# Routed results read at once in 112 and 9 partitions, scaled on ScalarE and GpSimd and summed on TensorE; all shared chunks ahead of the tiles

### Which function is being tuned?

```python
gate_probs = jax.nn.softmax(x @ gate_w.T, axis=-1)
top_v, top_i = jax.lax.top_k(gate_probs, TOP_K)          # TOP_K = 4
top_v = jax.nn.softmax(top_v, axis=-1)
combine = jnp.einsum('tk,tke->te', top_v, jax.nn.one_hot(top_i, E, dtype=x.dtype))
routed = jnp.zeros_like(x)
for e in range(E):                                       # E = 16
    routed = routed + combine[:, e:e + 1] * _mlp(x, re_w1[e], re_b1[e], re_w2[e], re_b2[e])
shared = jnp.zeros_like(x)
for j in range(SHARED):                                  # SHARED = 2
    shared = shared + _mlp(x, se_w1[j], se_b1[j], se_w2[j], se_b2[j])
return (routed + shared / SHARED).reshape(b, s, h)       # added to h outside
```

### What does the change do?

The results are read with two DMAs for each chunk of four sequences, one over partitions 0 to 111 (`LOW` = 121 // 16 * 16 = 112) and one over the other 9, all sixteen issued without a wait between them, into `back`, which now lies over the routed weights (`w_all`) and has room for all 32 sequences. GpSimd scales pick 1 in place, ScalarE picks 2 and 3, and TensorE sums the three with the bias product in PSUM, by matmuls with the identity. VectorE scales and adds pick 0, and then adds the PSUM sums. The gate weights are transposed for all chunks into one buffer, in the space of `hg_t`. The output is stored in the same two groups of partitions. `PRE` is 8: all shared chunks run ahead of the tiles. The diff, without the declarations of semaphores:

```diff
@@ -55,7 +55,7 @@
     WE = F + FB + FB * C
     U = 16
     R = 8
-    PRE = 6
+    PRE = 8
     GS = 8
     CAP = N + TS
     NULL_AT = E * CAP
...
@@ -64,6 +64,7 @@
     FIRST_G = 8
     EARLY = 26
     IN_LOOP = 3
+    LOW = S // 16 * 16
     MAGIC = 12582912.0
     BN_EPS = LN_EPS = 1e-5
     ATT_EPS = 1e-6
...
@@ -156,7 +157,7 @@
         gate_v = sb("gate_v", [S, K, B])
         comb = sb("comb", [S, B, EX])
         comb_b = sb("comb_b", [S, 2, CB, QR])
-        comb_t = sb("comb_t", [P, 2, S])
+        comb_t = h_flat[:, 0:NCH * S].rearrange("p (c s) -> p c s", c=NCH)
         act_t = sb("act_t", [P, 2, FB, CW])
         total = sb("total", [S, E])
         tiles_of = sb("tiles_of", [S, E])
...
@@ -178,7 +179,7 @@
         xg_ids = xg[:, :, :].bitcast(mybir.dt.uint32)
         yg = pad_v[:, 0:R * C].rearrange("p (n c) -> p n c", n=R)
 
-        back = w_flat[0:S, 0:8 * K * C].rearrange("s (n b k c) -> s n b k c", n=4, b=2, k=K)
+        back = w_all[:, :, :].rearrange("p e w -> p (e w)")[0:S, 0:B * K * C].rearrange("s (b k c) -> s b k c", b=B, k=K)
         ordered = nc.dram_tensor("ordered", [NULL_AT + SPARE * TS, C + 1], F32, kind="Internal").ap()
 
         results = nc.dram_tensor("results", [K * N + 2 * SPARE * TS, C], F32, kind="Internal").ap()
...
@@ -416,24 +418,18 @@
                 sp.wait_ge(yg_out[r], 16 * ((NT - r + R - 1) // R))
             items_y = results[0:K * N, :].rearrange("(b s k) c -> s b k c", s=S, k=K)
 
-            def fetch(m, r):
-
-                after(sp, routed_added, 2 * m - 6)
-                sp.dma_start(back[:, r, :, :, :], items_y[:, bass.ds(2 * m, 2), :, :]).then_inc(back_in[r], 16)
-
-            for m in range(4):
-                fetch(m, m)
-            with sp.Fori(4, B // 2 - 3, 4) as m:
-                for u in range(4):
-                    fetch(m + u, u)
-
-
-            with sp.Fori(0, NCH) as c:
-                sp.wait_ge(b2_added, c + 1)
-                sp.wait_ge(shared_sb, c + 1)
-                sp.dma_start(out.rearrange("b t c -> t b c")[:, bass.ts(c, CB), :],
-                             y_all[:, bass.ts(c, CB), :]).then_inc(stored, 16)
-            sp.wait_ge(stored, 16 * NCH)
+            halves = ((0, LOW), (LOW, S))
+            for c in range(NCH):
+                seqs = slice(c * CB, (c + 1) * CB)
+                for lo, hi in halves:
+                    sp.dma_start(back[lo:hi, seqs, :, :], items_y[lo:hi, seqs, :, :]).then_inc(back_in[c], 16)
+
+            for c in range(NCH):
+                seqs = slice(c * CB, (c + 1) * CB)
+                sp.wait_ge(y_done, c + 1)
+                for lo, hi in halves:
+                    sp.dma_start(out.rearrange("b t c -> t b c")[lo:hi, seqs, :], y_all[lo:hi, seqs, :]).then_inc(stored, 16)
+            sp.wait_ge(stored, 16 * 2 * NCH)
 
         W_ALL = 16 * (E // 4 * (1 + FB) + 3)
 
...
@@ -499,6 +495,12 @@
 
             for t in range(NT):
                 save(t)
+
+            for c in range(NCH):
+                pool.wait_ge(back_in[c], 32)
+                for b in range(c * CB, (c + 1) * CB):
+                    sc = nc.gpsimd.tensor_scalar(back[:, b, 1, :], back[:, b, 1, :], gate_v[:, 1, b:b + 1], None, ALU.mult)
+                sc.then_inc(scaled_pool, 1)
 
         @block.tensor
         def _(pe):
...
@@ -758,36 +760,27 @@
 
             pe.wait_ge(yg_sb, NT)
 
-            def turn_weights(m):
+            for m in range(NCH // 2):
                 pe.wait_ge(cb_sb, m + 1)
-                after(pe, cbt_sb, m, 10 ** 6)
                 for p in range(2):
-                    mm = nc.tensor.transpose(ps[:, 3, p * S:(p + 1) * S],
+                    mm = nc.tensor.transpose(ps[:, 2 + m // 2, (m % 2 * 2 + p) * S:(m % 2 * 2 + p + 1) * S],
                                              comb_b[:, p, :, :].rearrange("s b e -> s (b e)"), ident_s)
                 mm.then_inc(cbt_psum, 1)
 
-            def biases(m):
-                pe.wait_ge(cbt_sb, m + 1)
-                pe.wait_ge(b2_in, 16 * 2 * CB)
-                after(pe, b2_added, 2 * m, 10 ** 6)
-                for p in range(2):
-                    nc.tensor.matmul(ps[0:S, 6 + p, 0:CB * C], comb_t[:, p, :],
-                                     b2_sb[:, :, :].rearrange("p n c -> p (n c)"),
-                                     start=True, stop=True).then_inc(b2_psum, 1)
-
-            def up_two(c, n):
-                after(pe, f1_sb, c * (SH * FB) + n - 1, 10 ** 6)
-                nc.tensor.matmul(ps[:, n % 2, 0:CW], w1_sb[:, n // FB, n % FB * P:(n % FB + 1) * P],
-                                 xt_all[:, c * CB:(c + 1) * CB, :], start=True, stop=True).then_inc(f1_psum, 1)
-
-            for m in range(NCH // 2):
-                turn_weights(m)
-                if PRE + m < NCH:
-                    for n in range(SH * FB):
-                        up_two(PRE + m, n)
-                biases(m)
-                if PRE + m < NCH:
-                    down(PRE + m)
+            pe.wait_ge(b2_in, 16 * 2 * CB)
+            for c in range(NCH):
+                sums = ps[0:S, 4 + c % 4, 0:CB * C]
+                pe.wait_ge(cbt_sb, c // 4 + 1)
+                after(pe, y_done, c - 3)
+                nc.tensor.matmul(sums, comb_t[:, c, :], b2_sb[:, :, :].rearrange("p n c -> p (n c)"),
+                                 start=True, stop=False)
+                for k in range(1, K):
+                    if k == 1:
+                        pe.wait_ge(scaled_pool, c + 1)
+                    else:
+                        pe.wait_ge(scaled_act, c * (K - 2) + k - 1)
+                    mm = nc.tensor.matmul(sums, ident_s, back[:, c * CB:(c + 1) * CB, k, :], start=False, stop=(k == K - 1))
+                mm.then_inc(sums_psum, 1)
 
         @block.scalar
         def _(act):
...
@@ -930,14 +923,17 @@
 
             slots_of_tiles(act, slot)
 
-            for m in range(NCH // 2):
-                act.wait_ge(cbt_psum, m + 1)
-                after(act, b2_psum, 2 * m, 10 ** 6)
-                nc.scalar.copy(comb_t[:, :, :].rearrange("p n s -> p (n s)"), ps[:, 3, 0:2 * S]).then_inc(cbt_sb, 1)
-                if PRE + m < NCH:
-                    after(act, f2_psum, PRE + m, 10 ** 6)
-                    for n in range(SH * FB):
-                        gelu(PRE + m, n // FB, n % FB, 2)
+            act.wait_ge(down_psum, NT)
+            for h in range(2):
+                act.wait_ge(cbt_psum, 2 * h + 2)
+                nc.scalar.copy(comb_t[:, 4 * h:4 * h + 4, :].rearrange("p n s -> p (n s)"),
+                               ps[:, 2 + h, 0:4 * S]).then_inc(cbt_sb, 1)
+            for c in range(NCH):
+                act.wait_ge(back_in[c], 32)
+                for k in range(2, K):
+                    for b in range(c * CB, (c + 1) * CB):
+                        sc = nc.scalar.activation(back[:, b, k, :], back[:, b, k, :], ACT.Copy, scale=gate_v[:, k, b:b + 1])
+                    sc.then_inc(scaled_act, 1)
 
         @block.vector
         def _(dve):
...
@@ -1260,43 +1256,25 @@
             slots_of_tiles(dve, slot)
 
 
-            def combine(b, r, half):
-                for k in range(K):
-                    ins = v.scalar_tensor_tensor(y_all[:, b, :], back[:, r, half, k, :], gate_v[:, k, bass.ds(b, 1)],
-                                                 y_all[:, b, :], ALU.mult, ALU.add)
-                    if k < K - 1:
-                        ins.then_inc(part, 1)
-                        dve.wait_ge(part, b * (K - 1) + (k + 1))
-                    else:
-                        ins.then_inc(routed_added, 1)
-
-
             def turn_in(m):
                 after(dve, cbt_psum, m, 10 ** 6)
                 for p in range(2):
-                    cp = v.tensor_copy(comb_b[:, p, :, 0:EX], comb[:, bass.ds(8 * m + CB * p, CB), :])
+                    cp = v.tensor_copy(comb_b[:, p, :, 0:EX], comb[:, 8 * m + CB * p:8 * m + CB * p + CB, :])
                 cp.then_inc(cb_sb, 1)
 
-            def part_of_tail(m, last):
-                if not last:
-                    turn_in(m + 1)
-                dve.wait_ge(shared_sb, min(2 * m + 2, NCH))
-                for u in range(8):
-                    if u % 2 == 0:
-                        dve.wait_ge(back_in[u // 2], 16 * m + 16)
-                    combine(8 * m + u, u // 2, u % 2)
-                dve.wait_ge(routed_added, 8 * m + 8)
-                for p in range(2):
-                    dve.wait_ge(b2_psum, 2 * m + p + 1)
-                    seqs = y_all[:, bass.ds(8 * m + CB * p, CB), :].rearrange("s b c -> s (b c)")
-                    v.tensor_tensor(seqs, ps[0:S, 6 + p, 0:CB * C], seqs, ALU.add).then_inc(b2_added, 1)
-                if PRE + m < NCH:
-                    add_shared(PRE + m)
-
-            for m in range(B // 8):
-                if m == 0:
-                    turn_in(0)
-                part_of_tail(m, m == B // 8 - 1)
+            for m in range(NCH // 2):
+                turn_in(m)
+
+            dve.wait_ge(shared_sb, NCH)
```

(18 more changed lines are left out.)

### What did one profiled run look like?

How to read it: one execution, slowest core, us unless ns; L and a number is a source line. 1 busy time by engine, 2 the same in 40 slices (tenths; PEclk the granted TensorE clock), 3 DMA queues, 4 the chain that set the end, 5 groups by cost and what they waited for, 6 DMA issues and landing times.

```text
span 720.4 us, 17639 instructions
## 1 busy us (share of the span) xinstructions
PE 605.4 (84%) x4722; PEld 497.2 (69%) x4723; DVE 368.8 (51%) x1255; ACT 367.4 (51%) x1178; POOL 321.5 (45%) x372
## 2 busy tenths in 40 slices
PE   3679999999987999950099999999999999999932
PEld 1457777777754678640089999999999999995620
DVE  1636878888866553200034444444444444442997
ACT  2638888888872453410045555555555555554300
POOL 1042222216877787777624444444444444442000
PEclk9659999999995999985579999999999999999975
DMA  8970000001111231111132222222222222213755
GB/s 188 331 223 1 3 3 1 3 2 28 38 46 47 66 72 46 42 47 45 42 75 74 65 64 59 66 58 67 63 59 65 61 64 61 61 34 90 179 153 149
DMA packets 53584, 51.14 MB, mean 71 GB/s; under 512 B 11000, under 2 KB 43097, under 8 KB 53481
## 3 DMA queue, kind: packets, MB, share of 16 engines
q1 hardware_dynamic: 42738, 33.26, 18.2%
q0 software_dynamic: 10496, 16.95, 7.8%
q10 hardware_dynamic: 279, 0.07, 0.1%
HBM read 31.34 MB, written 21.00 MB: 73 GB/s over the span
## 4 chain that ended last, share of the span: by engine, by line
PE 57%; POOL 21%; issue 8%; DVE 8%; DMA 3%; ACT 1%; SPq 1%; DVEq 0%; POOLq 0%; ACTq 0%
PE ps L750 20%; POOL ordered L478 19%; PE ps L739 17%; DVE y_all L1265 6%; PE ps L730 2%; PE ps L645 2%; PE ps L629 2%; PE ps L602 2%; DMA w_flat<-xT 2%; PE ps L664 1%; PE ps L610 1%; PE ps L671 1%; PE ps L591 1%; PE ps L583 1%; PE ps L635 1%
## 5 line engine op out<-in xcount | busy, mean ns | idle before, releaser
L927 ACT ACTIVATE hg_t<-ps,w_flat 128x128 f32<-128x128 f32 x544 | 155.2, 368 | 188.7 <-PE ps L739 185.5
L497 POOL DMA_INDIRECT results<-pad_v,xg x136 | 135.3, 995 | 163.5 <-DVE pad_v L1258 160.7
L750 PE MATMUL ps<-w_all,hg_t 128*128 x1088 | 153.1, 284 | 11.8 <-issue 8.7
L478 POOL DMA_INDIRECT ordered<-store,slot_u x128 | 136.5, 1066 | 40.0 <-issue 30.3
L750 PEld LDWEIGHTS ps<-w_all,hg_t 128*128 128x128 f32 x1088 | 132.6, 192 | 25.5 <-issue 25.0
L739 PE MATMUL ps<-w_flat 128*128 128x128 f32 x1088 | 145.9, 278 | 0.0
L739 PEld LDWEIGHTS ps<-w_flat 128*128 128x128 f32 x1088 | 133.9, 194 | 0.3
L1240 DVE COPY w_flat<-w_all 128x516 f32 x136 | 59.9, 441 | 72.7 <-issue 72.7
L1258 DVE COPY pad_v<-ps 128x128 f32<-128x128 f32 x136 | 39.7, 292 | 93.7 <-PE ps L750 93.5
L730 PE MATMUL ps<-wide_sb,xg 128*128 128x128 f32 x136 | 37.8, 278 | 45.2 <-issue 44.5
L458 POOL TENSOR_SCALAR xln<-y_all,mean,rstd 121x128 f32<-121x128 f32 x32 | 25.4, 794 | 112.2 <-PE ps L652 75.4
(11 more groups left out here) (177 smaller groups left out, 752.2 us busy)
## 6 DMA issues: line engine op xcount, KB each, us to landing
xg<-ordered SPq DMA_DIRECT2D x136, 64.5 KB, 1.8
w_flat<-results SPq DMA_DIRECT2D x16, 484.0 KB
w_all<-re_w SPq DMA_DIRECT2D x4, 1024.0 KB, 8.3
w_all<-re_w SPq DMA_DIRECT2D x16, 256.0 KB, 7.1
results<-pad_v,xg POOLq DMA_INDIRECT x136, 2.3
ordered<-store,slot_u POOLq DMA_INDIRECT x128, 2.6
y<-y_all SPq DMA_DIRECT2D x8, 242.0 KB
w_flat<-xT SPq DMA_DIRECT2D x6, 187.5 KB
```

What stands on the lines that cost most here:

```text
L478: pool.indirect_dma_start(ordered, bass.IndirectOffsetOnAxis(ap=slot_u[:, k, b:b + 1], axis=0), x2_rows[:, b, :], None).then_inc(sorted_in ...
L497: pool.indirect_dma_start(results, bass.IndirectOffsetOnAxis(ap=xg_ids[:, t % U, C:C + 1], axis=0), yg[:, t % R, :], None).then_inc(yg_out ...
L750: mm = nc.tensor.matmul(ps[:, 4 + r % 2, 0:C], hg_t[:, r % 4, fb, :], w_all[:, e, at:at + C], start=(fb == 0), stop=(fb == FB - 1))
L927: g = nc.scalar.activation(hg_t[:, q % 4, fb, :], ps[:, 2 + q % 2, fb * TS:(fb + 1) * TS], ACT.Gelu, bias=w_t[:, q % 4, F + fb:F + fb + 1])
```

### What were the times without the change?

| what | value |
|---|---|
| median of the timed runs | 722.15 us |
| profiled execution, its own time | 722.25 us |
| its span in the trace | 720.4 us |
| busy: TensorE, VectorE, ScalarE, GpSimd | 84%, 51%, 51%, 45% of the span |
| VectorE, scale and add of the tail (L1265) | 128 instructions, 42.5 us, 350 ns each |
| VectorE, add of the bias sums (L1292) | 8 instructions, 5.1 us, 685 ns each |
| reads of `results` in the tail | 16 DMAs of 484 KB |
| stores of the output | 8 DMAs of 242 KB |

### Did it help?

New time over old: 0.9746, so faster.

The changed kernel took 704.05 us (median, 703.73 to 704.54), beside 721.99 for the kernel before, timed with it: a ratio of 0.9746, 95% interval 0.9732 to 0.9760. The profiled execution spans 702.5 us, where the one before spanned 720.4.

A forecast was written before the change was run, and what follows sets the result against it. Reads at 250 GB/s were to bound the tail, other engines needing less per chunk: 658.2 + 2 latency + 32 reads + 5 last chunk + 4.7 store + 1 queueing, about 703; predicted 704.5 us, range 699 to 713.

The forecast's parts named there:

- Two things limit it together: In the tail, 658.2 to 715.7 us: VectorE's four dependent scale-and-add instructions per sequence, and reads at 172 GB/s, limit together.
- The rate of the reads: Tail reads: 112 partitions put all sixteen DMA engines to work instead of eleven, 172 to 250 GB/s.
- When the chunks land: Tail reads from 658.2 us: 2 us latency, then 7.93 MB in about 32 us, 4 us per chunk of four sequences.
- What the engines need for a chunk: Tail, per chunk: ScalarE 3.0 us, GpSimd 3.2, VectorE about 2.2, TensorE 3.6 at full clock or 7.1 at half.
- TensorE's clock: In the tail: fallen during the wait for the first chunk, lags over one or two chunks, then catches up.
- The rival: TensorE stays at half clock in the tail, 8 x 7.1 = 57 us from 668, time 732 us; slower given 0.05.
- The last chunk: After the reads: 5 us, from ScalarE 3.0, matmul 0.9 and addition 0.7.
- The store: End of the tail: 4.7 us for the last store, plus 1 for stores queued behind reads.
- The sum: Tail terms added from 658.2 us: end at about 703, 17.5 less than 720.4.
- The shared chunks ahead of the tiles: Before the tiles: two shared chunks move into 40 us where TensorE idles during GpSimd's ordered-row writes, free.

### Why was the prediction right, and which of its terms were off?

The prediction was 704.5 us (699 to 713); the kernel took 704.05, against 721.99 before.

**The main cause of the outcome is that two limits of nearly equal height were lifted together: the rate at which the results are read (about 5.8 us for a chunk of four sequences), and VectorE's chain of four dependent scale-and-add instructions for each sequence (about 6.4 us a chunk).** Undoing either alone takes most of the gain back: with the changed kernel's reads put back to one DMA over 121 partitions it took 718.4 us; with all four picks put back on VectorE, 719.4; with both put back, 721.9. Starting from the last, the faster reads alone bring 2.5 us, the spread scaling alone 3.5, and both together 17.8. These kernels were timed in three groups, in which the kernel before took 721.05, 721.6 and 722.0, and the 3.5 is the least certain, as the ten runs with the reads put back lie from 714.6 to 724.6; the changed kernel's four runs, 703.7 to 704.5, are far from all of them. The kernel with both put back kept the rest of the change (room for all 32 sequences in `back`, all reads issued at once, the new stores, the shared chunks ahead) and was not faster than the kernel before, so the rest brings nothing by itself. Whether the two lifts need the larger room too was not tested. The prediction said this in its first step, "Two things limit it together".

**The rate of the reads.** It read a DMA share of 0.68 as eleven of sixteen engines for 121 partitions, and expected 250 GB/s from 172. The changed kernel read 250 GB/s. Between 664 and 690 us the share was 1.06 with the split, and 0.73 at 169 GB/s with the reads put back to 121 partitions and nothing else changed; 16 x 0.73 / 1.06 is 11.0 engines. The Trainium skill, page "DMA: Bandwidth & Descriptors", section "Why a DMA increments its semaphore by 16 and not by 1", states a rule for it: the largest number up to 16 that divides the slowest dimension on both sides is the number of engines, so 11 for 121 and 16 for 112. The trace agrees.

**When the chunks land.** The prediction put the last at 692 (2 us of latency, 32 of reads from 658.2); it landed at 693.2, from 657.3, so this term was 2 us too small. The first chunk landed at 664.4, 7.1 us after the start, where the prediction's terms make 6, and the other seven came 4.1 us apart on average, where it has 4.0.

**What the engines need for a chunk.** It expected ScalarE 3.0 us, GpSimd 3.2, VectorE 2.2, TensorE 3.6 at full clock, all under the 4 us of a read. ScalarE took 2.44: its instructions last 387 ns each, but overlap, so that eight take less than eight times that. GpSimd took 2.35: it was sized by a form with two operations (794 ns), and the one used has a single one (617 ns on average). VectorE took 1.8 to 2.0, and TensorE 3.4 where it works without a gap. So all four stay under the time of a read, as the prediction said, and TensorE is the nearest to it. How little GpSimd and VectorE disturb each other shows in the first chunk, where both begin together, beside the second, where VectorE comes later:

```profile
664.47 2.55 POOL L502 TENSOR_SCALAR w_all<-w_all,gate_v 121x128 f32<-121x128 f32 x4 [8.49 <-DMA w_all<-results]
664.48 1.28 DVE L1272 SCALAR_TENSOR_TENSOR y_all<-w_all,gate_v,y_all 121x128 f32<-121x128 f32 x4 [6.57 <-DMA w_all<-results]
...
668.74 2.35 POOL L502 TENSOR_SCALAR w_all<-w_all,gate_v 121x128 f32<-121x128 f32 x4 [1.73 <-DMA w_all<-results]
```

GpSimd's four instructions took 2.55 us beside VectorE's and 2.35 without, 0.2 us more. The Trainium skill, page "SBUF — State Buffer", section "Who interferes with whom", says that a VectorE instruction with two SBUF inputs contends with a GpSimd instruction that reads SBUF; the 0.2 us agree with that, and matter little here.

**TensorE's clock.** The prediction expected it fallen at the first chunk and back after one or two. The three identity matmuls of a chunk, from the timeline:

```profile
667.07 4.35 PE L782 MATMUL ps<-w_all,wide_sb 121*121 121x512 f32 x6 [6.73 <-POOL w_all L502]
...
672.12 2.74 PE L782 MATMUL ps<-w_all,wide_sb 121*121 121x512 f32 x6
```

4.35 us for the first chunk, 2.74 for the second; the granted clock was 0.50 (1.2 GHz) from 658 to 670 us and 1.00 (2.4 GHz) from 674 until 698. The rival, that it would stay at half clock and end at 732 us, did not come about.

**The last chunk, a mis-sized step.** The prediction gave it 5 us: ScalarE 3.0, one matmul 0.9, the addition 0.7, which make 4.6. From its landing at 693.2 to the end of the addition at 699.6 it took 6.3:

```profile
693.30 2.35 POOL L502 TENSOR_SCALAR w_all<-w_all,gate_v 121x128 f32<-121x128 f32 x4 [0.86 <-DMA w_all<-results]
...
696.02 2.74 PE L782 MATMUL ps<-w_all,wide_sb 121*121 121x512 f32 x6
696.04 1.13 DVE L1272 SCALAR_TENSOR_TENSOR y_all<-w_all,gate_v,y_all 121x128 f32<-121x128 f32 x4
698.87 0.69 DVE L1277 TENSOR_TENSOR y_all<-ps,y_all 121x512 f32<-121x512 f32 x1 [1.70 <-PE ps L782]
```

All three identity matmuls come behind GpSimd's pick, since that pick is the first of them in TensorE's program; I had counted only one behind the last scaling. TensorE was also not free when GpSimd ended at 695.65: its matmuls for the chunk before ran until 695.33 and the bias product of this one took 0.86 more, so the identity matmuls began 0.5 us later, at 696.19.

**The store.** I took the old 4.7 us for the last store and one more for stores queued behind reads. The 4.7 was misread: the addition that ended at 715.7 in the kernel before is that of the seventh chunk. The eighth's came right behind it and ended at 716.3, so 4.1 us were left:

```profile
715.00 1.29 DVE L1292 TENSOR_TENSOR y_all<-ps,y_all 121x512 f32<-121x512 f32 x2
```

In the changed kernel it was 2.9 us from the last addition to the end; the last read had landed 6 us earlier, so nothing was queued behind reads. The five kernels measured here with the new stores have 2.9 to 3.0 there, and the three with the old stores 4.1, so this end is 1.2 us shorter. The new stores use two groups of partitions, and a chunk is stored right behind its own addition, not in pairs; which of the two gives the 1.2 us is not shown.

**The sum.** The misses nearly cancel: start of the tail 0.9 early, reads 2 longer, last chunk 1.3 longer, end 2.8 shorter. The sum of 703 met 702.5 partly by that.

**The shared chunks ahead of the tiles.** The prediction called the move free. The kernel before with that alone took 719.4 us beside 721.6, so the move cost nothing; 1.0 us of the difference shows as a shorter tail, where two VectorE additions are gone, and the rest lies ahead of the tail with its cause open.

### What carries over to other kernels?

Where two limits of a stage lie close together (here 5.8 and 6.4 us a chunk), lifting one looks worthless when timed alone, 2.5 and 3.5 us here, while both together are worth 17.8. Read each limit's height from the profile and forecast the stage by the next one down, before dismissing a change that brought little by itself. The next one here is TensorE: 3.4 us a chunk against the 4.1 between two landings, and 21.8 us busy of the 24 between 674 and 698. By these numbers still faster reads could give at most about 0.7 us a chunk, an estimate that no run tests. A DMA share that stands still at a fraction such as 11/16 while transfers queue points at the shape of the transfer, and splitting the partitions into a multiple of 16 and a rest can bring the other engines in.

### What did the runs show of the hardware beyond that?

With the changed kernel's reads put back to 121 partitions, TensorE's granted clock fell again in the middle of the tail: 0.50 in 668 to 672 us, 1.00 in 676 to 680, and 0.71 in 684 to 688, with 1.83 us of matmuls in the 4 us before. The three identity matmuls of that chunk took 4.53 us in place of 2.84. The clock was back at 1.00 before the last chunks, so this is not what ended the kernel.

```profile
668.00:672.00 4.00, 2.57 (x3) 1.13 (x4) 0.13 (x1) 1.21 (x5) 1.38 (x3) 0.50 0.74 161
...
676.00:680.00 4.00, 3.19 (x8) 1.11 (x6) 1.19 (x3) 0.50 (x2) 0.44 (x1) 1.00 0.73 166
680.00:684.00 4.00, 1.83 (x3) 0.80 (x4) 0.86 (x3) 1.95 (x7) 2.12 (x4) 0.86 0.73 170
684.00:688.00 4.00, 3.72 (x7) 1.32 (x6) 1.19 (x4) 2.44 (x8) 2.34 (x4) 0.71 0.73 179
```

With all four picks on VectorE, the chain of dependent instructions was run with a wait after each of them and with one after three of every four. One wait fewer for every four was worth 0.4 us of 6.15 a chunk in the timelines, 3 us over the eight chunks; the kernels' times differ by 4.3 (723.7 and 719.4, the kernel before at 721.6 and 721.05 beside them).
